# Cross-attention loop of a decoder layer: GpSimd's extra work in other steps, the keys' low part before the clip, the first output projection later

## What was changed

Five things in the loop, and nothing that is computed changes. GpSimd adds beta to X in step 1, where it did so in step 7. The spread of the queries of b = 2 and b = 3 is done in two halves, in steps 8 and 10 and in steps 14 and 16, where both halves were done in step 7 and in step 13. The doubled copy of the linear weights is made in four parts in steps 17 to 20, where it was one instruction in step 9. VectorE keeps the low part of the keys ahead of the clip in each step, and does the four instructions that normalize a sequence in two steps (two and two) rather than in one. TensorE does the first output projection in step 14 after the values product of step 13, where it did it before.

```diff
--- before.py
+++ after.py
@@ -71,6 +71,7 @@
 CLIP = 50.0
 E_HI, E_LO = float(np.exp(np.float64(CLIP))), float(np.exp(np.float64(-CLIP)))
 RS_MAX = 0.3
+TWICE_PARTS = 4
 
 
 F = 1024
@@ -1184,18 +1185,16 @@
 
             @block.gpsimd
             def _(pool):
-                def spread_queries(b):
-
-                    g = b // 2
+                def spread_half(b, half):
+
                     if b >= 2:
 
                         pool.wait_ge(s_done, 2 * STEPS * (b - 1))
-                    for half in range(2):
-                        pool.wait_ge(q_low, 2 * g + half + 1)
-                        grp, shape = slice(half * 4, half * 4 + 4), [ROWS, GROUPS // 2, 2, S]
-                        nc.gpsimd.tensor_tensor(QS[b % 2][:, grp, :, :], QN[:, grp, (b % 2) * S:(b % 2 + 1) * S].unsqueeze(2).to_broadcast(shape),
-                                                D2[0:ROWS, :].unsqueeze(1).unsqueeze(3).to_broadcast(shape), ALU.mult).then_inc(qs_ready, 1)
-                    pool.wait_ge(qs_ready, 2 * b + 2)
+                    pool.wait_ge(q_low, 2 * (b // 2) + half + 1)
+                    grp, shape = slice(half * 4, half * 4 + 4), [ROWS, GROUPS // 2, 2, S]
+                    nc.gpsimd.tensor_tensor(QS[b % 2][:, grp, :, :], QN[:, grp, (b % 2) * S:(b % 2 + 1) * S].unsqueeze(2).to_broadcast(shape),
+                                            D2[0:ROWS, :].unsqueeze(1).unsqueeze(3).to_broadcast(shape), ALU.mult).then_inc(qs_ready, 1)
+                    pool.wait_ge(qs_ready, 2 * b + half + 1)
 
                 nc.gpsimd.memset(ONES[:, :], 1.0).then_inc(ones_ready, 1)
 
@@ -1209,8 +1208,9 @@
                 pool.wait_ge(queries.bias_in, 32)
                 for q in range(SPLIT_LEAD - KT, SPLIT_LEAD):
                     context.split_low(nc, pool, q)
-                spread_queries(0)
-                spread_queries(1)
+                for b in range(2):
+                    for half in range(2):
+                        spread_half(b, half)
                 for n in range(ALL):
                     if n + SPLIT_LEAD < ALL:
                         context.split_low(nc, pool, n + SPLIT_LEAD)
@@ -1219,18 +1219,20 @@
 
                             pool.wait_ge(w_clamped, c + 1)
                             nc.gpsimd.tensor_tensor(CF[:, :], HF[:, :], CF[:, :], ALU.subtract).then_inc(w_rest, 1)
-                    if n == STEPS + 1:
+                    if n == 1:
 
                         pool.wait_ge(xn_ready, PAIRS)
                         pool.wait_ge(small_in, 16 * 6)
                         nc.gpsimd.tensor_tensor(X[:, :, :], X[:, :, :], BET[:, :].unsqueeze(1).to_broadcast([T, PAIRS, H]), ALU.add).then_inc(x_biased, 1)
                         pool.wait_ge(x_biased, 1)
-                        spread_queries(2)
-                    if n == STEPS + 3:
+                    for b in range(2, B):
+                        for half in range(2):
+                            if n == (b - 1) * STEPS + 2 + 2 * half:
+                                spread_half(b, half)
+                    if n >= 3 * STEPS - 1 and n < 3 * STEPS - 1 + TWICE_PARTS:
                         pool.wait_ge(w_ready, LINEAR_PIECES)
-                        nc.gpsimd.tensor_scalar(WL2[:, :], WL8[:, :], 2.0, None, ALU.mult).then_inc(w_twice, 1)
-                    if n == 2 * STEPS + 1:
-                        spread_queries(3)
+                        part = slice((n - 3 * STEPS + 1) * FT * H // TWICE_PARTS, (n - 3 * STEPS + 2) * FT * H // TWICE_PARTS)
+                        nc.gpsimd.tensor_scalar(WL2[:, part], WL8[:, part], 2.0, None, ALU.mult).then_inc(w_twice, 1)
 
             @block.tensor
             def _(pe):
@@ -1350,7 +1352,7 @@
                     if g == 0:
 
                         pe.wait_ge(w_ready, LINEAR_PIECES)
-                        pe.wait_ge(w_twice, 1)
+                        pe.wait_ge(w_twice, TWICE_PARTS)
 
                     pe.wait_ge(gate_ready, 2)
                     pe.wait_ge(up_ready, 2)
@@ -1375,12 +1377,12 @@
                         project_queries(1, n // 2 - 1)
                     if unit_at(n) is not None:
                         context.products(nc, pe, unit_at(n), bank[K_BANK], bank[V_BANK])
-                    if n == 2 * STEPS + 2:
-                        project_delta(0)
                     if n:
                         values_product(n - 1)
                         if n % STEPS == 0:
                             denominators(n // STEPS - 1)
+                    if n == 2 * STEPS + 2:
+                        project_delta(0)
                     if n == 3 * STEPS:
                         pe.wait_ge(id_ready, 1)
                         turn_quantized(0)
@@ -1696,9 +1698,9 @@
                 context.keep_low(nc, dve, EARLY_UNITS - 1, bank[K_BANK])
                 for n in range(ALL):
                     b, u = divmod(n, STEPS)
-                    clip(n)
                     if unit_at(n) is not None:
                         context.keep_low(nc, dve, unit_at(n), bank[K_BANK])
+                    clip(n)
                     if b and u == 0:
                         read_output(b - 1)
                     add_up(n)
@@ -1711,8 +1713,8 @@
                         weight_step(c, step)
                     if n == STEPS:
                         scale_bias()
-                    if b and u == 1:
-                        for step in range(4):
+                    if b and u in (1, 2):
+                        for step in (2 * u - 2, 2 * u - 1):
                             normalize_output(b - 1, step)
                     if n == 2 * STEPS + 3:
                         for step in (READ, STATS, AGGR, EPSV, CENTER):
```

## The program it belongs to

```python
# x: (32, 56, 256); ctx: (32, 1500, 256); mask: (32, 1500); 16 heads of 16
x = x + latent_attention(layernorm(x))
h = layernorm(x)
q, k, v = split_heads(h @ Wq.T + bq), split_heads(ctx @ Wk.T + bk), split_heads(ctx @ Wv.T + bv)
scores = clip(q @ k.T / sqrt(16), -50, 50)
scores = clip(where(mask, scores, -10000.), -50, 50)
probs = softmax(scores)
probs = probs / (probs.sum(-1) + 1e-8)
delta = clip(residual_scale, 0, 0.3) * ((probs @ v) @ Wo.T + bo)
x = x + layernorm(delta) * gamma + beta
n = layernorm(x)                                  # operands below rounded to fp8 (e4m3)
x = x + qdot(gelu(qdot(n, w_gating[0])) * qdot(n, w_gating[1]), w_linear)
```

## Baseline

| | before |
|---|---|
| median of 3 runs | 307.3 us (306.34 to 308.09) |
| span of the profiled execution | 314.1 us (core 4; the eight cores 298.3 to 314.1 us) |
| mean granted TensorE clock | 0.819 on core 4; 0.899 on core 0 |
| TensorE (PE) busy | 268.4 us, 85% |
| VectorE (DVE) busy | 203.9 us, 65% |
| ScalarE (ACT) busy | 160.3 us, 51% |
| GpSimd (POOL) busy | 103.7 us, 33% |
| DMA queue 1 | 37.68 MB, 49.7% of 16 engines |

### One profiled run, no edit

The page is one execution under the profiler, slowest core; times in us unless marked ns, Lnnn a source line. Parts: engine busy times, 40 slices in busy tenths (PEclk is TensorE's granted clock), DMA queues, the critical chain, the costliest instruction groups (busy, mean ns, idle before and its releaser), DMA issues. The chain is left out here.

```text
span 314.1 us, 6201 instructions; the slowest of 8 cores (298.3 to 314.1 us)
## 1 busy us (share of the span) xinstructions
PE 268.4 (85%) x2414; PEld 236.6 (75%) x2414; DVE 203.9 (65%) x326; ACT 160.3 (51%) x309; POOL 103.7 (33%) x97
## 2 busy tenths in 40 slices
PE   0699289999999889999999989989939999877464
PEld 0699149899878568899999978979928998876253
DVE  2005902889854135548597799995993899934855
ACT  2157144558555415647586762736813666627342
POOL 0042001678954116322423674926450220000000
PEclk9999688888888888688888875859975899969667
DMA  6999807540201108898667827557927146700000
GB/s 138 303 217 244 222 1 205 137 90 2 66 2 18 50 16 183 254 208 170 169 148 193 187 67 159 171 134 203 194 65 176 23 92 149 156 3 0 2 15 15
DMA packets 29342, 38.07 MB, mean 121 GB/s; under 512 B 10242, under 2 KB 27650, under 8 KB 29314
## 3 DMA queue, kind: packets, MB, share of 16 engines
q1 hardware_dynamic: 29314, 37.68, 49.7%
HBM read 19.01 MB, written 0.23 MB: 61 GB/s over the span
## 5 line engine op out<-in xcount | busy, mean ns | idle before, releaser
L1435 ACT ACTIVATE xa_PB<-banks,xa_BIA,xa_SCL 125x896 f32<-125x896 f32 x48 | 51.0, 1096 | 29.4 <-PE banks L1272 29.4
L137 POOL TENSOR_TENSOR all_CW<-all_CTX,all_CH 128x500 fp32r<-128x500 f32 x24 | 37.5, 1562 | 70.7 <-ACT all_CH L132 67.1
L1562 DVE TENSOR_SCALAR xa_PB<-xa_PB 125x1792 f32<-125x1792 f32 x24 | 33.2, 1384 | 23.9 <-ACT xa_PB L1435 23.7
L1577 DVE TENSOR_TENSOR xa_ACC<-xa_ACC,xa_PB 125x896 f32<-125x896 f32 x35 | 41.0, 1172 | 0.7
L1272 PE MATMUL banks<-xa_QS,xa_stack 96*125 96x112 f32 x256 | 37.3, 306 | 2.5 <-DMA xa_stack<-all_KXhigh 2.5
L1272 PEld LDWEIGHTS banks<-xa_QS,xa_stack 96*125 96x125 f32 x256 | 35.1, 222 | 5.4 <-DMA xa_stack<-all_KXhigh 2.8
L162 PE MATMUL banks<-all_WVhigh,all_CH 128*125 128x256 f32 x96 | 30.1, 314 | 0.0
L162 PE MATMUL banks<-all_WVlow,all_CH 128*125 128x256 f32 x96 | 30.0, 312 | 0.0
L162 PE MATMUL banks<-all_WVhigh,all_CW 128*125 128x256 f32 x96 | 29.9, 311 | 0.0
L153 PE MATMUL banks<-all_CH,all_WKhigh 128*128 128x500 f32 x48 | 24.4, 508 | 2.9 <-DVE all_KXlow L184 2.9
L173 ACT ACTIVATE all_KXhigh<-banks,all_bk 128x500 fp32r<-128x500 f32 x24 | 16.3, 678 | 18.0 <-PE banks L153 18.0
(11 more groups left out here) (211 smaller groups left out, 585.8 us busy)
## 6 DMA issues: line engine op xcount, KB each, us to landing
xa_stack<-all_KXhigh SPq DMA_DIRECT2D x64, 125.0 KB, 2.4
all_CTX<-in_ctxT SPq DMA_DIRECT2D x12, 500.0 KB, 4.8
all_stack<-all_KXhigh SPq DMA_DIRECT2D x32, 125.0 KB, 2.4
xa_stack<-all_KXlow SPq DMA_DIRECT2D x32, 125.0 KB, 2.4
fw_QUT<-in_W_quT SPq DMA_DIRECT2D x4, 512.0 KB, 10.3
fw_QUT<-in_W_o SPq DMA_DIRECT2D x4, 512.0 KB, 9.2
xa_RAW<-in_w_gating SPq DMA_DIRECT2D x4, 512.0 KB, 4.3
all_stack<-all_KXlow SPq DMA_DIRECT2D x16, 125.0 KB, 2.3
```

The lines of the kernel that those rows point to most:

```text
L137: nc.gpsimd.tensor_tensor(self.CW[:, j % 2, kt, :], self.CTX[:, j % 2, kt, :], self.CH[:, j % 2, kt, :], ALU.subtract).then_inc(self.low, 1)
L1435: nc.scalar.activation(PB[:, n % PB_RING, i, :, :], banks[0:TK, 2 * i:2 * i + KT, 0:QW], ACT.Exp, scale=SCL[:, at:at + 1], bias=BIA[:, at: ...
L1562: nc.vector.tensor_scalar(e, e, E_HI, E_LO, ALU.min, ALU.max).then_inc(clipped, 1)
L1577: nc.vector.tensor_tensor(acc, before, PB[:, n % PB_RING, i, :, :], ALU.add).then_inc(summed, 1)
```

## On the chip

Change in run time: +1.7%.

The kernel with the change took 312.0 us (median of 4 runs, 310.7 to 312.4) against 307.0 us before (4 runs): a ratio of 1.017, with a 95% interval of 1.013 to 1.020. The medians in this document are over all runs of a kernel; the ratios are over the runs alone in which neither group of four cores was held back against the other, so a ratio can differ from the quotient of the medians. The profiled execution took 312.35 us; its slowest core, core 5, had a span of 310.5 us, and the other cores 299.0 to 305.6 us.

What follows compares the result with a forecast made beforehand. TensorE was taken to set the loop's pace, except in steps 9, 11 and 14, where VectorE lags. The sum was 307.3 - 3.7 - 3.7 - 1 + 1 = 299.9 us, stated as 300.0 us, range 294.5 to 306 us.

Steps and rivals of the forecast that it cites:

- the two stalls in steps 9 and 11: TensorE steps 9 and 11, slow because VectorE lags: each was to lose its whole excess, 3.7 us.
- the 4.8 us wait of step 14 stays in the main: TensorE's wait in step 14: values product fills some, normalized output comes behind one more clip and addition; 1 us gained.
- Given back: Steps 17 to 20: the copy's four parts, 1.6 us each, can stand in the way of clips; 1 us lost.
- the strongest way to the other side: Normalized output later than the fill, copy's parts stalling steps 17 to 20 by 3.7 us each: 309 us; slower 0.06.

## Afterwards

### Why the prediction was wrong

The prediction was 300.0 us, from 307.3 us, with a range of 294.5 to 306; the kernel took 312.0 us.

- **Right: the two stalls in steps 9 and 11 go.** The prediction counted 3.7 us each. On a core at full clock step 9 fell from 11.5 to 5.6 us and step 11 from 11.2 to 6.1 us, more than counted. For step 11 the named cause holds: the doubled copy on GpSimd had blocked VectorE. In the kernel before with only the copy moved, step 11 took 5.6 us; with the copy put back in step 9 of the changed kernel it took 11.2 us, although the keys' low part now passed the clip, because the additions stood instead (6.47 us for 2.2). Step 9 stayed at 11.2 us with the copy alone moved. It was free with the clip put ahead of the low part again (5.9 us) and nearly so with the normalization put back into one step (6.8 us). What these two kernels share, and the one with only the copy moved has not, is GpSimd's addition of beta and spread of the queries in other steps. So these moves are the likely cause for step 9, and neither of the two changes on VectorE is needed for it; the moves alone were not run.

- **Not counted: the new order on VectorE costs waits of its own.** TensorE got short waits for the keys' low part in steps 7, 8, 10 and 11, of 1.1, 1.0, 0.9 and 0.4 us, and one of 1.0 us in step 17. With the clip put first again step 7 was back at 5.6 us, from 7.0, and the kernel took 301.1 us. In what way the order makes the low part late isn't shown. VectorE stands idle ahead of the low part for 16.8 us, against 6.7 before (on the slowest cores), but 8.7 us of that lie in step 15, behind TensorE's long wait, and none in steps 3 to 14.

- **Wrong, and the step that failed: "the 4.8 us wait of step 14 stays in the main", with 1 us gained.** The wait became 8.2 us. The prediction saw that the normalized output would come behind one more clip and addition, and took the values product that fills the wait for the larger of the two. The fill is about 1 us (0.97 us on TensorE). Between the reciprocal and CN, VectorE's clip and its two additions took 2.77 and 2.83 us, so CN came 6.6 us behind the reciprocal, where it came 3.2 us behind it in the kernel before and 0.6 us with the normalization in one step and the rest as changed. TensorE's greater lead is not what lengthened the wait: counted from step 0 on core 2, TensorE reached the projection 6.7 us earlier than before (93.5 us for 100.2), and the reciprocal also ended 6.7 us earlier (95.0 for 101.7), but CN only 3.3 us (101.6 for 104.9). The wait grew by these 3.4 us. Steps 14 and 15 took 24.0 us in place of 22.8, as step 15 was 0.9 us shorter, where the prediction had them 1 us shorter in all and an undivided normalization made them 13.9 us on the same core.

- **Given back: the size was wrong.** The prediction took 1 us for the copy's four parts in steps 17 to 20. On the core at full clock these steps took 25.3 us for 18.6, so 6.7 us were given back. The parts ran back to back (7.28 us) against TensorE's steps 18 and 19, TensorE paused three times for 0.2 to 0.5 us there, and its granted clock fell to 0.5, the lower level of 1.2 GHz: steps 19 and 20 took 11.3 us for 6.8. On one core it stayed at 0.50 to the end of the loop, steps 21 and 22 taking 13.3 us where another core of the same execution took 7.5.

The prediction had named as the strongest way to the other side a normalized output later than the fill is long, together with delays in steps 17 to 20 that grow into stalls of 3.7 us, and put it at 309 us. The first half came. The second came otherwise: no pause there was over 1.1 us, and the low clock made most of the cost.

**The main cause of the measured outcome** is the late normalized output, together with the low clock that the loop ran into behind it. The changed kernel took 312.0 us, 1.017 of the kernel before. With only the output path undone (the normalization in one step and the projection in its old place) it took 299.3 us, 0.981 (0.975 to 0.986) of the one before, on a chip where that took 306.4 us; with the projection moved one step further back it took 299.2 us (ratio 0.960, 0.953 to 0.967). Both leave the copy's four parts and the new order of clip and low part as they are. But the output path isn't the only edit that wins back most of the metric: with the clip alone put first again, and the output path late as it was (a wait of 6.9 us), the kernel took 301.1 us, 0.990 (0.983 to 0.996) of the one before.

A typical core was no slower after the change (300.9 against 301.3 us in the median of those at a mean clock of 0.855 or more; 300.3 on the second chip). It is there that the output path weighs more: 294.6 us with it undone and 289.2 us with the projection a step later, against 297.7 us with the clip put first. Of the 7.5 us that a core at full clock had gained by step 14, steps 14 and 15 took 1.2 and steps 17 to 20 the rest. The metric is the slowest core: in the four runs it took 308.8 to 310.5 us at a mean clock of 0.860 to 0.872, and the profiled one of them had about 31 us at low clock between step 19 and the second projection. With the output path as before, no core of seven runs took longer than 298.1 us.

**What stays open.** The low clock at the end needs more than one thing. With the output path undone the three pauses were there at the same length, and on six of eight cores the clock did not fall. With the copy moved into the idle stretch of step 14 the pauses were gone, the fall with them, and the kernel took 309.0 us (306.9 to 314.0), its slowest core being one with a mean clock of 0.83. With the clip first the fall was gone too. Why one core comes back to full clock in 10 us and another not in 30 the traces don't show. Nor were the two halves of the output path (the split on VectorE, the place on TensorE) run apart. That the split matters most is read from the rows: it moved CN by 6.0 us against the undivided normalization, the place on TensorE by the 1 us of the values product.

**Where GpSimd and VectorE meet.** While GpSimd made the copy, VectorE's clip took 5.94 us for 1.08 us and its two additions 6.47 us for 2.2, but the keys' low part never more than 0.74 us on any core of any run. In the Trainium skill, "GPSIMD Engine Reference", section "Specifications", says that GpSimd's way to SBUF is shared with VectorE, and that VectorE instructions in a two-port mode or with two SBUF inputs compete with it. The traces agree for the additions, which read two inputs from SBUF, and for the low part, which reads one of its two from PSUM; in which mode the clip runs no run here shows.

### What to carry to other kernels

When a stall is taken away, look at the next thing that the freed engine will need and ask whether its producer has also become earlier; if not, the gain is a wait there. With the output path undone, six cores stalled in step 11 and then waited 1.6 us for the normalized output; the two that stalled less there waited 5.8 and 4.9 us. Work of one engine that is cut in two so that other work can pass has to be priced with that other work at its contended length, not at its usual one: the clip took 2.77 us there, not 1.08. And where the metric is the slowest of eight cores, a low clock that one core keeps is the time: 310.5 us, against a median of 300.9.

### What the runs showed of the hardware

- TensorE can be busy without a gap and stay at the lower clock: 13.30 of 13.30 us busy at 0.50 on core 5 of the kernel after, within some 31 us at that level, while core 2 of the same execution was back at full clock after 10 us with the same work.
- A wait of 1.6 us for CN left the clock at 1.00; the 8.2 us wait was followed by a step at 0.63. A wait of 4.8 us was followed by a step at 0.55 in the kernel before, and by one at 0.98 in the kernel with only the copy moved.
- In the kernel before, core 4 took 6.5 us a step at a granted 0.81 until the stall of step 11, and at 1.00 behind it (5.6 us in step 13): a stall can also end that level. It need not: cores 0 and 1 of the kernel after waited 6.5 us for CN in step 14 and were at 0.81 again from step 16 to step 22. Cores 2 and 3 of the same die ran at 1.00 between their low stretches meanwhile. Removing the stalls helped the held cores less: with the projection in step 15, cores under 0.855 took 297.2 us in the median (302.4 before), the others 289.2 (301.3).
- The copy took 5.36 us on GpSimd while VectorE was idle, 6.22 us in one piece beside VectorE's clip, and 7.28 to 7.95 us in four parts beside a busy VectorE.
